# A graph network's last expert layer: rows fetched and returned by a list of slots instead of a sorted copy

**Profile.** One profiled execution on the slowest core, in us unless ns is written; L12 is line 12 of the kernel. 1 busy time (PEld: TensorE's weight loads), 2 busy tenths in 40 slices (PEclk: granted clock), 3 DMA queues, 4 the chain that ended last, 5 costly groups with the idle time before them and its releaser, 6 DMA issues. The chain is left out here.

```text
span 7083.6 us, 91221 instructions
## 1 busy us (share of the span) xinstructions
PE 5474.1 (77%) x24270; PEld 3285.7 (46%) x24271; DVE 3395.7 (48%) x9196; ACT 1981.7 (28%) x3867; POOL 3252.6 (46%) x3954
## 2 busy tenths in 40 slices
PE   7759769877737684994666999999999999766365
PEld 1124224433313343882224565666666665644254
DVE  7832882177787761116998232333333322344312
ACT  0311141122224411222775222232322322122111
POOL 3776777777777755666700715600000000177112
PEclk9779979988969986997996999999999999755587
DMA  3023012344414314673005422222222221101055
GB/s 113 16 58 96 3 23 84 95 124 131 128 31 119 100 13 127 190 199 80 1 3 193 96 83 86 85 93 79 87 80 88 84 86 59 34 8 8 12 187 165
DMA packets 511130, 592.87 MB, mean 84 GB/s; under 512 B 179281, under 2 KB 429852, under 8 KB 510844
## 3 DMA queue, kind: packets, MB, share of 16 engines
q1 hardware_dynamic: 394428, 445.71, 20.1%
q0 software_dynamic: 116416, 143.55, 8.6%
HBM read 398.49 MB, written 187.14 MB: 83 GB/s over the span
## 5 line engine op out<-in xcount | busy, mean ns | idle before, releaser
L2859 PE MATMUL gg_p_all<-gg_edges,gg_tail 128*128 128x384 bf16 (+2 forms) x2700 | 840.8, 312 | 0.0
L3067 DVE SCALAR_TENSOR_TENSOR gg_gates<-gg_into,gg_per_edge,gg_p_all 128x384 f32<-128x384 uint16 (+2 forms) x216 | 123.8, 575 | 1088.7 <-PE gg_p_all L2887 1088.7
L2859 PE MATMUL gg_p_all<-gg_edges,nodes 128*128 128x384 bf16 (+2 forms) x2700 | 602.3, 313 | 35.4 <-DMA gg_much_rows<-row_table,gg_who 30.4
L2859 PE MATMUL gg_p_all<-gg_edges,gg_main 128*128 128x384 bf16 (+2 forms) x2700 | 600.1, 312 | 25.5 <-DMA gg_much_rows<-row_table,gg_who 25.5
L3257 POOL DMA_INDIRECT gs_from_rows<-src_table,gat_src_row x312 | 294.9, 945 | 484.2 <-SPq L133 389.4
L2931 ACT CAST gg_edges<-gg_packed 128x3200 bf16<-128x3200 uint16 x150 | 427.9, 2853 | 226.2 <-DMA gg_packed<-cell_counts 226.2
L1223 POOL DMA_INDIRECT hs_keys<-kv_table,hgt_key_row x416 | 394.3, 948 | 144.8 <-issue 79.8
L527 POOL DMA_INDIRECT hgt_once<-hgt_scatter_what,hgt_scatter_at x392 | 403.3, 1029 | 118.6 <-issue 89.1
L527 POOL DMA_INDIRECT hgt_sorted<-hgt_scatter_what,hgt_scatter_at x392 | 391.7, 999 | 117.6 <-issue 85.1
L2482 PE MATMUL ce_p_cell<-ce_hot_at,e_picks 128*128 128x512 f16 (+1 forms) x1280 | 251.9, 325 | 232.5 <-DVE ce_hot_at L2427 166.0
L3133 POOL DMA_INDIRECT gg_main<-row_table,gg_who x3 | 2.9, 955 | 930.6 <-DMA row_table<-gg_tail 930.6
(11 more groups left out here) (606 smaller groups left out, 11496.5 us busy)
## 6 DMA issues: line engine op xcount, KB each, us to landing
gg_packed<-cell_counts SPq DMA_DIRECT2D x150, 800.0 KB
e_w<-in_L_ffn_W_dram SPq DMA_DIRECT2D x64, 1024.0 KB
kv_table<-hp_kr SPq DMA_DIRECT2D x50, 1024.0 KB
e_w<-in_L_ffn_W_dram SPq DMA_DIRECT2D x56, 512.0 KB
cell_counts<-cell_acc SPq DMA_DIRECT2D x5, 4000.0 KB
row_table<-nodes SPq DMA_DIRECT2D x42, 384.0 KB
row_table<-gg_tail SPq DMA_DIRECT2D x84, 192.0 KB
row_table<-gg_main SPq DMA_DIRECT2D x42, 384.0 KB
```

The costliest lines, as they stand in the source:

```text
L2859: pe.matmul(p_all[:, half, 0:n], part_of(step, t, part)[:, half * P:(half + 1) * P], edges[:, turn % 2, t, 0:n], start=t == 0 and part == ...
```

**Timings so far.**

| what | number |
|---|---|
| time, median of three runs | 7076.26 us |
| the profiled execution's own time, and its span | 7085.41 us, 7083.6 us |
| TensorE busy, whole span | 5474.1 us (77%) |
| TensorE busy from 6830 to 6990 us | 159.69 of 160 us, granted clock 1.00 |
| DMA from 6830 to 6990 us | 229 GB/s, engines busy 0.74 |
| GpSimd busy from 6830 to 6990 us | 0.00 us |

**Task.**

```python
def L1_ffn(x, W_gat, att_src, att_dst, b_gat, ln_gamma, ln_beta, W1, b1, W2, b2, edge_index):
    # x: [16, 128, 256] in the original sizes; here 3125 rows of 256
    ...                                   # graph attention over 32768 edges and the loops
    scores = _layernorm(agg, ln_gamma, ln_beta).reshape(M, HEADS, NUM_EXPERTS).mean(1)
    topk_s, topk_i = jax.lax.top_k(scores, 2)
    w = jax.nn.softmax(topk_s, axis=-1)
    out = jnp.zeros_like(x)
    for ei in range(4):
        g = jnp.where(topk_i == ei, w, 0.0).sum(-1)
        hh = jax.nn.gelu(x @ W1[ei] + b1[ei], approximate=False)   # 256 -> 512
        out = out + g[..., None] * (hh @ W2[ei] + b2[ei])          # 512 -> 256
    return out
...
x = x + L1_ffn(_layernorm(x, axis=-1)[None], ...)[0]
```

**Modification.** For the second expert layer alone:

- `save_rows` writes `y` to a table in token order, by SyncE, in the stage of the attention's scores.
- `place_tokens` gives out the places and the owners, and scatters nothing.
- `list_slots`, new, turns the list around: for each slot it makes the row of `y` that is asked for (`asker`) and the row of the result table that the answer goes to (`answer`), one row per pick and token. VectorE builds one-hot marks of the places' low 7 bits and high bits, and 50 matmuls sum them into a table of 128 by 56 slots. Empty slots ask for row 0 and answer to rows behind the table.
- `listed_experts` is `routed_experts` with the rows gathered by GpSimd, in six buffers instead of two, and each result column scattered by GpSimd.
- `mix_rows` loads the results of both picks, in token order, in ten plain transfers, and stores the output in pieces while later pieces are mixed.
- The sorted table of this layer, and its clearing at the start of the kernel, are gone.

```diff
@@ place_tokens
         dve.tensor_copy(places[:, :], place_f[:, :]).then_inc(placed, 1)
+        dve.wait_ge(placed, 1)
...
+    if slots is None:
+        return

+def list_slots(g, tag, places, asker, answer):
...
+        ch.inc(dve.tensor_scalar(low_i[:, :], places[:, :], P - 1, None, ALU.bitwise_and))
+        ch.step(dve.tensor_scalar(high_i[:, :], places[:, :], 7, None, ALU.logical_shift_right))
...
+        shape = [P, turns, cols]
+        ch.step(dve.tensor_tensor(high_hot[:, :, :], high[:, :].unsqueeze(2).to_broadcast(shape),
+                                  g.count_bf[:, 0:cols].unsqueeze(1).to_broadcast(shape), ALU.is_equal))
+        dve.tensor_scalar(marked[:, :, 0, :], high_hot[:, :, :], lane[:, 0:1], None, ALU.mult).then_inc(marked_ready, 1)
+        dve.tensor_tensor(marked[:, :, 1, :], high_hot[:, :, :],
+                          g.count_bf[:, 1:turns + 1].unsqueeze(2).to_broadcast(shape), ALU.mult).then_inc(
+                              marked_ready, 1)
+        for k in range(pieces):
+            some = slice(k * step, (k + 1) * step)
+            wide = [P, step, P]
+            dve.tensor_tensor(low_hot[:, some, :], low[:, some].unsqueeze(2).to_broadcast(wide),
+                              g.count_bf[:, 0:P].unsqueeze(1).to_broadcast(wide), ALU.is_equal).then_inc(low_ready, 1)
+        dve.wait_ge(listed, 1)
...
+    def _(pe):
+        pe.matmul(p_lane, g.before_bf[:, :], g.ones_bf[:, 0:1], start=True, stop=True).then_inc(lane_done, 1)
+        pe.wait_ge(marked_ready, 2)
+        for j in range(turns):
+            if j % step == 0:
+                pe.wait_ge(low_ready, j // step + 1)
+            mm = pe.matmul(p_list[:, 0:2 * cols], low_hot[:, j, :], marked[:, j, :, :].rearrange("p k c -> p (k c)"),
+                           start=j == 0, stop=j == turns - 1)
+        mm.then_inc(listed, 1)

+def save_rows(g, tag, y, table):
...
+        for t in range(0, g.tiles, step):
+            sp.dma_start(table[t * P:(t + step) * P, :].rearrange("(t p) d -> p t d", p=P),
+                         y[:, t:t + step, :]).then_inc(saved, 16)

+def listed_experts(g, tag, table, made, asker, answer, owners, w1, b1, w2, b2, ln_g, ln_b):
...
+    held = 6
+    rows = sb("rows", [P, held, subs, dim])
...
+    def _(pool):
+        def fetch(c):
+            if c >= held:
+                pool.wait_ge(s["turned"], c - held + 1)
+            for j in range(subs):
+                at = c * subs + j
+                pool.indirect_dma_start(
+                    out=rows[:, c % held, j, :], out_offset=None, in_=table,
+                    in_offset=bass.IndirectOffsetOnAxis(ap=asker[:, at:at + 1], axis=0)).then_inc(rows_in[c % held], 16)
+        for c in range(held):
+            fetch(c)
+        for c in range(chunks):
+            for j in range(subs):
+                at = c * subs + j
+                pool.wait_ge(s["out_ready"], at + 1)
+                pool.indirect_dma_start(
+                    out=made, out_offset=bass.IndirectOffsetOnAxis(ap=answer[:, at:at + 1], axis=0),
+                    in_=outs[:, c % 2, j, :], in_offset=None).then_inc(stored[c % 2], 16)
+            if c + held < chunks:
+                fetch(c + held)
...

+def mix_rows(g, tag, made, shares, nodes_x, out):
+    step = 5
...
+    def _(sp):
+        for b in range(pieces):
+            tiles = slice(b * step, (b + 1) * step)
+            for k in range(2):
+                sp.dma_start(rows[:, k, tiles, :], by_pick[:, k, tiles, :]).then_inc(got[b], 16)
+        for b in range(pieces):
+            since, until = b * step, min((b + 1) * step, whole)
+            sp.wait_ge(mixed, 2 * until)
+            sp.dma_start(out[since * P:until * P, :].rearrange("(t p) d -> p t d", p=P),
+                         nodes_x[:, since:until, :]).then_inc(stored, 16)
...
+    def _(dve):
+        for t in range(g.tiles):
+            if t % step == 0:
+                dve.wait_ge(got[t // step], 32)
+            for k in range(2):
+                if k:
+                    dve.wait_ge(mixed, 2 * t + 1)
+                dve.scalar_tensor_tensor(out=nodes_x[:, t, :], in0=rows[:, k, t, :], scalar=shares[:, k, t:t + 1],
+                                         in1=nodes_x[:, t, :], op0=ALU.mult, op1=ALU.add).then_inc(mixed, 1)

@@ build_rest
-            clear_tables(g, "clear", (slots0, slots1))
+            clear_tables(g, "clear", (slots0,))
...
-                gat_scores(g, gat, src_table, to_row, edge_feats, hots, att)
-                segment_softmax(g, gat, att, False)
-                gat_sum(g, gat, edge_feats, att, hots, sums)
+                    with together(g):
+                        save_rows(g, "sy", y, asked1)
+                        gat_scores(g, gat, src_table, to_row, edge_feats, hots, att)
+                    segment_softmax(g, gat, att, False)
+                    gat_sum(g, gat, edge_feats, att, hots, sums)
...
-                    place_tokens(g, "pl1", picks, places, owners, y, slots)
-        routed_experts(g, "e1", slots, made, owners, ins["L1_ffn_W1"], ins["L1_ffn_b1"], ins["L1_ffn_W2"],
-                       ins["L1_ffn_b2"], None, None)
-        gather_mixed(g, "mx1", made, places, shares, x)
-    store_nodes(g, x, out)
+                    place_tokens(g, "pl1", picks, places, owners, y, None)
+                    list_slots(g, "li1", places, asker, answer)
+        listed_experts(g, "e1", asked1, made, asker, answer, owners, ins["L1_ffn_W1"], ins["L1_ffn_b1"],
+                       ins["L1_ffn_W2"], ins["L1_ffn_b2"], None, None)
+        mix_rows(g, "mx1", made, shares, x, out)
```

More of the change, by code:

```diff
@@ L2093, in _, with sb @@
         pool.wait_ge(moved, 16 * turns)
+@phase
+def list_slots(g, tag, places, asker, answer):
+    nc = g.nc
+    turns, cols = places.shape[1], asker.shape[1]
+    pieces = 5
+    step = turns // pieces
+    trash = turns * P
+    assert turns % pieces == 0 and turns < P and 2 * cols < 512
+    ctx = g.scope
+    def sb(name, shape, dt=F32):
+        return ctx.enter_context(nc.sbuf_tensor(f"{tag}_{name}", shape, dt))
+    low_i, high_i = sb("low_i", [P, turns], I32), sb("high_i", [P, turns], I32)
+    low, high = sb("low", [P, turns], BF16), sb("high", [P, turns], BF16)
+    lane = sb("lane", [P, 1])
+    after_lane = sb("after_lane", [P, 1])
+    trash_row = sb("trash_row", [P, cols])
+    low_hot = sb("low_hot", [P, turns, P], BF16)
+    high_hot = sb("high_hot", [P, turns, cols], BF16)
+    marked = sb("marked", [P, turns, 2, cols], BF16)
+    turn_of, row_of = sb("turn_of", [P, cols]), sb("row_of", [P, cols])
+    second, empty = sb("second", [P, cols]), sb("empty", [P, cols])
+    p_list = ctx.enter_context(nc.psum_tensor(f"{tag}_p_list", [P, 512], F32))
+    p_lane = p_list[:, 2 * cols:2 * cols + 1]
+    chain, lane_done = g.sem(f"{tag}_chain"), g.sem(f"{tag}_lane_done")
+    marked_ready, low_ready, listed = g.sem(f"{tag}_marked"), g.sem(f"{tag}_low_ready"), g.sem(f"{tag}_listed")
+    block = g.block
+    @block.vector
+    def _(dve):
+        ch = Chain(dve, chain)
+        ch.inc(dve.tensor_scalar(low_i[:, :], places[:, :], P - 1, None, ALU.bitwise_and))
+        ch.step(dve.tensor_scalar(high_i[:, :], places[:, :], 7, None, ALU.logical_shift_right))
+        ch.inc(dve.tensor_copy(low[:, :], low_i[:, :]))
+        ch.inc(dve.tensor_copy(high[:, :], high_i[:, :]))
+        dve.wait_ge(lane_done, 1)
+        ch.step(dve.tensor_copy(lane[:, :], p_lane))
+        ch.step(dve.tensor_scalar(after_lane[:, :], lane[:, :], float(trash + P), None, ALU.add))
+        ch.inc(dve.tensor_scalar(trash_row[:, :], g.count_f[:, 0:cols], float(P), after_lane[:, 0:1], ALU.mult, ALU.add))
+        shape = [P, turns, cols]
[11 more added lines that the diff above has]
+        dve.wait_ge(listed, 1)
+        ch.step(dve.tensor_copy(turn_of[:, :], p_list[:, cols:2 * cols]))
+        ch.inc(dve.scalar_tensor_tensor(out=row_of[:, :], in0=turn_of[:, :], scalar=float(P), in1=p_list[:, 0:cols],
+                                        op0=ALU.mult, op1=ALU.add))
+        ch.inc(dve.tensor_scalar(second[:, :], turn_of[:, :], float(g.tiles + 1), float(-g.tiles * P), ALU.is_ge,
+                                 ALU.mult))
+        ch.step(dve.scalar_tensor_tensor(out=empty[:, :], in0=turn_of[:, :], scalar=0.0, in1=trash_row[:, :],
+                                         op0=ALU.is_equal, op1=ALU.mult))
+        ch.inc(dve.scalar_tensor_tensor(out=second[:, :], in0=row_of[:, :], scalar=float(-P), in1=second[:, :],
+                                        op0=ALU.add, op1=ALU.add))
+        ch.inc(dve.scalar_tensor_tensor(out=answer[:, :], in0=row_of[:, :], scalar=float(-P), in1=empty[:, :],
+                                        op0=ALU.add, op1=ALU.add))
+        ch.wait()
+        ch.step(dve.tensor_scalar(asker[:, :], second[:, :], 0.0, None, ALU.max))
+    @block.tensor
+    def _(pe):
[7 more added lines that the diff above has]
+        mm.then_inc(listed, 1)
@@ L2096, in routed_experts @@
+@phase
```

(203 more changed lines are left out.)

12 lines of the change are left out of this document (removed).

**Effect.** New time over old: 0.9887, so faster.

The changed kernel takes 7001.9 us (median of four runs, 6998.29 to 7002.49) against 7078.49 us for the kernel before (four runs, 7075.08 to 7083.39). The ratio is 0.9887, with an interval of 0.9875 to 0.9898: faster by 76.6 us.

The account below looks back on a forecast made before the run. GpSimd's row scatters and gathers were taken to pace the stages around the experts, TensorE being full in the experts. Savings of 41 + 31 - 1, about 70 us, gave 7006 us, range 6988 to 7028.

Parts of the forecast that it names:

- The two gains: Before the experts, list instead of scatter: 41 us saved; at the end, plain loads and store: 31 us saved.
- The front: From the places to the experts' start: the list replaces the scatter, 41 us saved.
- The list was to end 24 us after: Before the experts: list ends about 24 us after the places instead of 66 us.
- the 50 matmuls that sum the marks into the list: In the list's stage: at 0.23 us each, they partly follow the last marks, 5 us.
- The start of the experts after the list: Between list and experts: the start stays 8 to 10 us.
- VectorE's 14,800 elements: In the list's stage: 1.05 ns each on long rows, 15.5 us, plus 3 us for small operations.
- The experts, forecast unchanged: Expert stage: GpSimd issues four indirect transfers a chunk, 5.1 us of 7.7, so no change.
- for the last scatter's landing: At the end of the expert stage: 1 us added.
- Loads and stores of the mix: At the end: 6.6 MB loaded, 3.2 MB stored, 52 us, perhaps 50; 31 us saved.
- VectorE's 50 operations of the mix: In the mix: 0.48 us each, staying beneath the loads and stores.
- The table beside the scores and the dropped clearing: The y table and dropped clearing lie beside stages that GpSimd paces: nothing.
- The rival of the forecast: Expert stage: GpSimd's ordered queue paces a chunk at 10.5 us, takes back 78 us, 7084 us; chance of slower 0.03.

**Why the prediction came out right, and where its steps missed.**

The prediction was 7006 us, within 6988 to 7028; measured were 7001.9 us, against 7078.5 before. The two gains were foreseen for the right reason. The passage from the experts to the mix was not, and the sum came near in part by luck.

The main cause of the 76.6 us is that 100 transfers which GpSimd issued one by one while the other engines waited, 50 scatters ahead of the experts and 50 gathers behind them, left the path. A list, ready 18.6 us after the places, replaces the first 50, and ten plain loads the others, with the output's store beneath the mix for another 8.7 us. The trace puts 45.8 us on the front (73.3 us from the owners to the first transposed rows became 27.5) and 37.2 us on the back (85.2 us from the last result to the end became 48.0), less 4.2 us in the experts. Runs with one part alone bear it out. With the list and the gathers alone the kernel took 7029.9 us, its front gaining 44.8 us and its back nothing; with the scatter of results and the plain mix alone it took 7047.9 us, its back gaining 41.8 us and its front losing 5.7. Before it was 7080.4 us in the same comparison. Their gains, 50.5 and 32.5 us, add up to 83.0 us against 76.6 for the whole, in which GpSimd's drain ahead of the mix is 4.6 us longer than with the scatter of results alone, and the experts are slower than with either part.

Step by step:

- The front, forecast at 41 us, gave 45.8. The list was to end 24 us after every pick's place was known; it ends 18.6 us after them (6723.60 against 6704.99 us). The mis-sized term is the 50 matmuls that sum the marks into the list, put at 5 us behind VectorE's last marks. Most ran between the marks: VectorE waited 1.21 us for them. The start of the experts after the list, forecast to stay at 8 to 10 us, took 9.7, but of other parts. Before, 4.13 us of it were GpSimd's drain after the scatters; the block of the list has none, and instead the first chunk's rows are gathered only then, so that TensorE began on them 8.5 us after the list (6732.14 against 6723.60 us). That this step held is luck. VectorE's 14,800 elements, put at 15.5 us, took 14.0, as one of the three wide operations on 2800 elements ran in 0.95 us and the others in 3.07.
- The experts, forecast unchanged, took 219.4 us instead of 215.2. TensorE waits 4.0 us in total for a chunk's weights and biases, 0.2 before. With gathers alone that wait is 1.1 us, with scatters alone 1.5. From the third chunk's rows to the last result it took 199.0 us before, 199.7 with gathers alone, 201.0 with scatters alone and 203.8 with both. Each adds a little, and both add more than the two together. The Trainium skill, DMA: Bandwidth & Descriptors, section "Issuing engines are not separate DMA queues", says that transfers started by different engines interleave on the same 16 DMA engines; the traces agree in that TensorE waited longer for weights and biases with 56 of GpSimd's transfers beside them (1.1 and 1.5 us) than with none (0.2), and longest with 112 (4.0). Which transfer delayed which was not tried.
- Between the experts and the mix the forecast added 1 us, "for the last scatter's landing". This is the step that failed. The next stage starts 12.9 us after the last result instead of 3.8, 9.1 us more. The block cannot end before GpSimd has drained its queue: 9.20 us after 112 indirect transfers, 4.63 us after the 56 of the kernel with the scatter of results alone, 4.13 us after the 50 scatters of the kernel before. That is 82 to 83 ns for each. In the kernel with 56 transfers in the block, the stretch from the last result to the end was shorter than with 112 by 4.6 us, just the drain's difference.
- That miss was paid back by another. Loads and stores of the mix were put at 50 us, from the store before, 3.1 MB in 16.9 us. They took 35.1 us, from 6965.58 us to the end, and moved 311 GB/s over the 29.5 us of the mix. The 16.9 us were too long a measure: they run from the last mixed row, and the store was issued only 2.6 us later, at 7069.27 us, after a drain of GpSimd that ended at 7068.5 us. The Trainium skill, DMA: Bandwidth & Descriptors, section "Bandwidth", gives 341 GB/s as measured for a transfer of 1 MB that GpSimd issued. The 311 GB/s here come near it, though they are for ten loads of 640 KB and the first stores, all issued by SyncE.
- VectorE's 50 operations of the mix were to stay beneath the transfers. It was the other way: they run 23.00 us without a gap and pace the mix. With the output stored in one piece afterwards they still took 23.00 us, and the end came 8.7 us later.
- The table beside the scores and the dropped clearing were put at nothing, and no change of the stages around them shows.
- The rival of the forecast, GpSimd's ordered queue pacing a chunk at 10.5 us and taking the gain back, did not come about with rows gathered six chunks ahead. It is real: with three ahead, a chunk took about 13 us and the kernel 7137.6 us, 136 us more than with six. TensorE's waits for rows made 96.5 us of that. Its own work made some 40 us: the second layer's 16 matmuls took 5.31 us after a wait, at a granted clock of 0.68, and 3.62 us with six ahead, at 1.00.

The total was near because the misses went in opposite directions. The mix began 9.1 us later after the last result where 1 us was allowed, and the experts took 4.2 us more; the mix's transfers took 15 us less than was put for them, and the front gave 4.8 us more. Together the misses make some 7 us, so the trace shows 78.8 us where 41 + 31 - 1 = 71 were forecast.

**What to carry to other kernels.**

When one engine issues many small indirect transfers between two barriers, invert the list on idle engines and gather where the rows are used, so that the issuing runs beneath other work; in token order the answers can then be loaded plainly. Count how far ahead the gathers run: in an ordered queue that also scatters, three chunks against six here decided between 7138 and 7002 us. And price what an engine has to finish before its block can end, not only its last transfer: with gathers alone the drain lay under the experts, and with scatters to the last chunk it lay on the path.

**What the runs showed of the hardware.**

- GpSimd's drain at the end of a block cost 82 to 84 ns per indirect transfer in blocks of up to 112: 4.13 us after 50, 4.63 us after 56, 9.20 us after 112, and in earlier blocks of scatters of the kernel before 2.02 us after 24, 3.32 us after 40 and 6.59 us after 80. In each the data had landed before the drain began. During the 9.20 us the DMA engines moved nothing. The rate does not hold for larger blocks: after 136 scatters the drain took 2.78 us, after 176 5.78 us, after 312 3.16 us; why stays open. Nor does it hold where the drain begins while gathers are still being issued, as in the 9.38 us for 56 gathers under the experts. The line of the kernel before, for its 50 scatters:

```profile
L133 POOLq DRAIN  x2: 34/2083/4132, 6774.5 to 6779.3; - x2
```

- An indirect transfer of GpSimd that meets a long operation of VectorE with two inputs can be held about until that operation ends and then take its own 1 us. Two scatters beside such operations took 3.36 and 3.40 us against 0.97: they began at 6701.21 and 6704.88 us, the operations ended at 6703.47 and 6707.43 us, and the scatters ended 1.10 and 0.85 us later. The Trainium skill, SBUF — State Buffer, section "Who interferes with whom", says that a VectorE instruction with two inputs from SBUF contends with a GpSimd instruction that reads SBUF, and calls the port pair they share an exclusive lock. The 3.36 and 3.40 us agree. Beside five further two-input operations of 1.48 us each the scatters took 1.09 to 1.10 us, which is no full block; why these differ stays open.
- One of the three wide operations of the list, on 2800 16-bit elements with one tensor input and a number per partition, took 0.95 us where those with two tensor inputs took 3.07.
